# Mixture-of-experts kernel on one Trainium2 core: expert rows weighted at eviction and added into DRAM by scatters, final normalisation on VectorE

## The chip, the cores and the metric

The kernel runs on one core of one Trainium2 chip. The metric is the device time of one execution in microseconds; the median of three runs is 1892.86 us (1890.48 to 1893.2).

## The reference

One layer of a graph network over 1250 nodes of width 1024: a normalised input goes through two graph convolutions and a linear-attention mixer; their sum with the input is x1. Then comes a mixture of experts, and only it is touched by the change:

```
y = layernorm(x1)
logits = y @ router_w.T + router_b;  v, idx = top_k(logits, 2);  w = softmax(v)
for e in range(8):
    cw = sum(where(idx == e, w, 0))
    out += cw * (gelu(y @ w1[e].T + b1[e]) @ w2[e].T + b2[e])
result = x1 + layernorm(out + y) * ln_w + ln_b
```

## The kernel before

Every engine has its own instruction stream, and the streams meet at semaphores. Nodes lie in T = 10 chunks of 128. Before the experts, a loop over the chunks (`f_body`) makes x1 and y, stores y into DRAM rows (`y_rows`) and x1 + ln_b into `x1_d`, and computes the router's logits.

**Placing.** VectorE (DVE) picks the two experts of each node and gives each of the 2500 (node, expert) pairs a slot in one of MOE_GROUPS = 17 groups of 256 slots, each group holding rows of one expert. A product of one-hot matrices on TensorE (PE) turns slots into node numbers, `node_i` (L2001); the number of the expert of each group is `expert_i` (L2006). The two softmax weights are `cw` (L2009 to L2011).

**Groups.** For each group GpSimd (POOL) gathers two tiles of 128 rows of y by an indirect DMA (L683, after a copy of the indices into `gidx`, L680); PE transposes them (`turn`, L761), ScalarE (ACT) and DVE split them into two f16 parts (L1376, L2016). PE makes four blocks f = 0 to 3 of the hidden layer with 24 matmuls each (L1140 to L1142), ACT applies the gelu (L1389) and splits (L1392), DVE makes the low part (L2026); then PE multiplies by the second matrix (L1154 to L1156). In the same group the 4 MB of weights of the next one arrive: SyncE (SP) loads eight 512 KB pieces into four staging buffers (L446), and behind each gelu ACT converts two of them (L1398) and DVE makes their low parts (L2034), which frees the buffers. PE begins block f only when the gelu of block f-2 has been applied, since two PSUM banks hold the blocks in turn. DVE evicts four blocks of the result, scaled and with the expert's bias `b2_bc` added (L2045), into `yo`; POOL stores `yo` into `moe_rows` by two plain DMAs of 512 KB (L698).

**Tail.** With all groups stored, POOL gathers for each chunk the two rows of each node from `moe_rows` (`take`: L714, L717). DVE adds them with weights `cw` to y, which was loaded into `acc` as one 5 MB transfer during the placing (L665, L2070), takes mean and variance (L2075 to L2081), POOL raises the variance to -1/2 (L724), DVE makes the shift (L2086), ACT normalises (L1414), POOL multiplies by ln_w (L728), DVE adds x1 (L2059), and SP stores the result (L464). Gathers run two chunks ahead; POOL takes its steps in the order L724, gathers for chunk c+2, L728.

## Time and profile before

| | |
|---|---|
| median of three runs | 1892.86 us (1890.48 to 1893.2) |
| profiled execution, its own time | 1889.92 us |
| its span, first to last instruction | 1888.4 us |
| busy: PE, DVE, ACT, POOL | 1725.7, 1096.2, 595.9, 491.3 us |
| mean granted clock of PE | 0.96 |

The profiled execution has 1.5 us around its span and is 0.16% below the median. Busy shares are averages over stages with different limits: PE is busy for nearly all of the span up to the last group and not at all behind it.

### The profile page before, as it was taken

How to read it: one execution, taken by the hardware profiler on the slowest of the kernel's cores; microseconds unless marked ns; L12 is line 12 of the kernel's file. 1: busy time of each engine (PE TensorE's matmuls, PEld its weight loads, DVE VectorE, ACT ScalarE, POOL GpSimd, SP SyncE). 2: the span in 40 equal slices, each digit the busy share in tenths (PEclk: the TensorE clock that was granted, in tenths of full speed). 3: DMA queues.
4: the chain of work that ended last, by engine and by line, in shares of the span. 5: the costliest groups of instructions: out<-in, count | busy, mean ns of one | idle time of the engine just before them, and what ended most of it. 6: DMA issues, size and time to landing. Idle time of an engine off the chain costs nothing. (4 is left out here: it accounts for less than half of the span.)

```text
span 1888.4 us, 28973 instructions
## 1 busy us (share of the span) xinstructions
PE 1725.7 (91%) x10116; PEld 956.8 (51%) x10116; DVE 1096.2 (58%) x2072; ACT 595.9 (32%) x816; POOL 491.3 (26%) x511
## 2 busy tenths in 40 slices
PE   7999999999999999999999999999849999999800
PEld 3454444444555544555555444444436666777500
DVE  6766868755676434788743312434457777766365
ACT  4442223223355311333311111100125555555211
POOL 2212111278544376000000000222211111111066
PEclk9999999999999999999999999999969999999955
DMA  6210101201110143102122121322178888888554
GB/s 230 77 61 24 45 23 45 79 24 48 43 45 23 55 168 114 49 23 86 64 91 67 35 67 38 105 91 89 74 288 304 300 303 300 302 304 294 223 177 144
DMA packets 68624, 232.45 MB, mean 123 GB/s; under 512 B 12352, under 2 KB 12608, under 8 KB 68544
## 3 DMA queue, kind: packets, MB, share of 16 engines
q1 hardware_dynamic: 39600, 141.80, 21.4%
q0 software_dynamic: 28944, 89.59, 13.6%
q8 instruction: 49, 0.80, 0.2%
q14 instruction: 31, 0.25, 0.0%
HBM read 187.02 MB, written 44.34 MB: 123 GB/s over the span
## 5 line engine op out<-in xcount | busy, mean ns | idle before, releaser
L751 PE MATMUL ps<-wslot,act_hi 128*128 128x512 f16 x1280 | 486.2, 380 | 2.4 <-DVE act_lo L1487 1.5
L752 PE MATMUL ps<-wslot,act_hi 128*128 128x512 f16 x1280 | 486.1, 380 | 0.0
L753 PE MATMUL ps<-wslot,act_lo 128*128 128x512 f16 x1280 | 485.8, 380 | 0.0
L753 PEld LDWEIGHTS ps<-wslot,act_lo 128*128 128x128 f16 (+1 forms) x1280 | 125.4, 98 | 151.7 <-issue 1.1
L751 PEld LDWEIGHTS ps<-wslot,act_hi 128*128 128x128 f16 (+1 forms) x1280 | 125.4, 98 | 142.4 <-issue 4.1
L752 PEld LDWEIGHTS ps<-wslot,act_hi 128*128 128x128 f16 (+1 forms) x1280 | 125.4, 98 | 139.0 <-issue 0.8
L2034 DVE SCALAR_TENSOR_TENSOR wslot<-stage,wslot 128x1024 f16<-128x1024 f32 x128 | 153.0, 1223 | 52.9 <-ACT wslot L1398 52.1
L525 POOL DMA_INDIRECT bucket_rows<-pay,idx x157 | 167.6, 1068 | 50.5 <-issue 45.1
L1140 PE MATMUL ps<-xT_hi,wslot 128*128 128x256 f16 x544 | 149.1, 274 | 0.0
L1141 PE MATMUL ps<-xT_lo,wslot 128*128 128x256 f16 x544 | 149.0, 274 | 0.0
L1142 PE MATMUL ps<-xT_hi,wslot 128*128 128x256 f16 x544 | 149.0, 274 | 0.0
L1398 ACT ACTIVATE wslot<-stage 128x1024 f16<-128x1024 f32 x128 | 129.9, 1045 | 43.0 <-DMA stage<-in_weights 42.9
L518 POOL TENSOR_TENSOR nrm<-ssq,half_pow 128x8 f32<-128x8 f32 x40 | 78.2, 1955 | 238.1 <-DVE ssq L1683 237.8
L1442 DVE SCALAR_TENSOR_TENSOR wslot<-stage,wslot 128x1024 f16<-128x1024 f32 (+1 forms) x80 | 104.1, 1342 | 11.9 <-ACT wslot L1180 11.8
L1154 PE MATMUL ps<-wslot,gelu_hi 128*128 128x512 f16 x272 | 103.1, 379 | 0.0
L1155 PE MATMUL ps<-wslot,gelu_hi 128*128 128x512 f16 x272 | 103.1, 379 | 0.0
L1156 PE MATMUL ps<-wslot,gelu_lo 128*128 128x512 f16 x272 | 103.1, 379 | 0.0
L698 POOL DMA_DIRECT2D moe_rows<-yo x34 | 19.0, 560 | 311.0 <-DVE yo L2045 308.6
L1180 ACT ACTIVATE wslot<-stage 128x1024 f32 (+1 forms) x80 | 80.0, 1045 | 57.8 <-DMA stage<-in_weights 57.8
L999 PE MATMUL ps<-act_hi,wslot 128*128 128x512 f16 (+1 forms) x384 | 82.5, 339 | 0.0
L1247 ACT ACTIVATE k_hi<-kb 128x512 f16<-128x512 f32 x40 | 25.2, 630 | 180.0 <-DVE kb L1700 180.0
L1087 PE MATMUL ps<-z_hi,adj 128*128 128x512 f16 x200 | 75.8, 379 | 0.0
(298 smaller groups left out, 2866.7 us busy)
## 6 DMA issues: line engine op xcount, KB each, us to landing
stage<-in_weights SPq DMA_DIRECT2D x208, 512.0 KB, 4.9
moe_rows<-yo POOLq DMA_DIRECT2D x34, 512.0 KB
b_bc<-in_b SPq DMA_DIRECT2D x17, 512.0 KB, 6.3
xin<-in_x SPq DMA_DIRECT2D x10, 512.0 KB, 5.8
xin<-in_x POOLq DMA_DIRECT2D x10, 512.0 KB, 5.1
mixed<-mo POOLq DMA_DIRECT2D x10, 512.0 KB, 3.8
xm<-mixed POOLq DMA_DIRECT2D x10, 512.0 KB, 4.4
y<-yb POOLq DMA_DIRECT2D x10, 512.0 KB, 4.2
```

Of the source, the lines that this page charges most:

```text
L525: pool.indirect_dma_start(out=bucket_rows, out_offset=bass.IndirectOffsetOnAxis(ap=idx[:, n:n + 1].bitcast(U32), axis=0), in_=pay[:, n, :] ...
L751: pe.matmul(ps[:, b, :], lh, w_at(s, pos, 0, 0, 512), start=(pos == 0), stop=False)
L752: pe.matmul(ps[:, b, :], lh, w_at(s, pos, 1, 0, 512), start=False, stop=False)
L753: m = pe.matmul(ps[:, b, :], ll, w_at(s, pos, 0, 0, 512), start=False, stop=(pos == KC - 1))
L1140: pe.matmul(o, w_at(slot, k, 0, f * P, P), rh, start=(k == 0), stop=False)
L1141: pe.matmul(o, w_at(slot, k, 0, f * P, P), rl, start=False, stop=False)
L1142: m = pe.matmul(o, w_at(slot, k, 1, f * P, P), rh, start=False, stop=(k == KC - 1))
L1154: pe.matmul(ps[:, 4 + b, :], gh, wh, start=(k == 0), stop=False)
L1155: pe.matmul(ps[:, 4 + b, :], gh, wl, start=False, stop=False)
L1398: act.activation(wslot[:, 8 * (1 - par) + 4 * j + f, 0, :], t, ACT.Copy, scale=SW)\
L1442: dve.scalar_tensor_tensor(at(1), stage[:, j, :], SW, at(0), ALU.mult, ALU.subtract)\
L2034: dve.scalar_tensor_tensor(at(1), t, SW, at(0), ALU.mult, ALU.subtract)\
```

## The change

The rows of the experts are no longer kept in `moe_rows` and gathered back. A second copy of y is stored into `sums` (one more 512 KB store for each chunk, and one for 128 spare rows that the empty slots point to). During the placing DVE also scatters the weights into slots: four products of one-hot matrices and weights (`tile_cw`), 40 more small matmuls on PE, `cw_slot`, `cw_y` and the row numbers `sum_i`; node numbers get one step more. PE, ACT and SP now wait for the second step of `nodes_made`. In each group ACT makes `b2_cw`, the bias times the weight of each slot (two instructions of 128x1024), and DVE's eviction uses the weight and `b2_cw`. POOL adds each tile of `yo` to `sums` with an indirect DMA that accumulates; each waits until the one before has landed. The copies into `gidx` are gone, and POOL's loop over groups is written out. When all have landed, SP loads the ten chunks of the sums; DVE takes the statistics and makes the result in two instructions, (acc - mean) * ln_w and then * rstd + x1. The 5 MB load of `acc` during the placing, the gathers of the tail, ACT's part of the tail and POOL's product are gone.

```
--- before.py
+++ after.py
-        moe_rows = dram("moe_rows", [MOE_TILES * P, D])
+        sum_rows = dram("sums", [NP + P, D])
+        sum_d = sum_rows[0:NP, :].rearrange("(t p) d -> p t d", p=P)
...
-            sp.wait_ge(S["nodes_made"], 1)
+            sp.wait_ge(S["nodes_made"], 2)
...
             sp.dma_start(x1in[:], x1_d).then_inc(S["x_in2"], 16)
+            for h in range(2):
+                sp.wait_ge(S[f"yo_out{h}"], 32 * (MOE_GROUPS // 2 + (1 - h)))
+            for c in range(T):
+                if c == 2:
+                    sp.wait_ge(S["x_in2"], 48)
+                if c > 3:
+                    sp.wait_ge(S[f"x_in{c % 4}"], tail_full(c - 4))
+                sp.dma_start(acc[:, c, :], sum_d[:, c, :]).then_inc(S[f"x_in{c % 4}"], 16)
...
-                pool.dma_start(y_d[:, ds(c, 1), :].rearrange("p a d -> p (a d)"), yb[:, j, :])\
-                    .then_inc(S[f"rows_out{j}"], 16)
+                for rows_d in (y_d, sum_d):
+                    pool.dma_start(rows_d[:, ds(c, 1), :].rearrange("p a d -> p (a d)"), yb[:, j, :])\
+                        .then_inc(S[f"rows_out{j}"], 16)
...
+            pool.dma_start(sum_rows[NP:NP + P, :], yb[:, 1, :]).then_inc(S["rows_out1"], 16)
             for j in range(2):
-                pool.wait_ge(S[f"rows_out{j}"], 16 * T // 2)
+                pool.wait_ge(S[f"rows_out{j}"], 32 * (T // 2) + 16 * j)
             for j in range(2):
                 pool.wait_ge(S[f"res_out{j}"], 16 * T)
-            pool.dma_start(acc[:], y_d).then_inc(S["acc_in"], 16)
...
+            def gather(n):
+
+                if n > 3:
+                    pool.wait_ge(S["x_T"], n - 3)
+                pool.indirect_dma_start(
+                    out=xg[:, n // 2 % 2, n % 2, :], out_offset=None, in_=y_rows,
+                    in_offset=bass.IndirectOffsetOnAxis(ap=node_i[:, n:n + 1].bitcast(U32), axis=0))\
+                    .then_inc(S[f"xg_in{n // 2 % 2}{n % 2}"], 16)
+
+            def add_rows(n):
+
+                g = n // 2
+                pool.wait_ge(S["y_evac"], 2 * n + 2)
+                if n % 2 == 1:
+                    pool.wait_ge(S[f"yo_out{g % 2}"], 32 * (g // 2) + 16)
+                elif n > 0:
+                    pool.wait_ge(S[f"yo_out{1 - g % 2}"], 32 * ((g + 1) // 2))
+                pool.indirect_dma_start(
+                    out=sum_rows, out_offset=bass.IndirectOffsetOnAxis(ap=sum_i[:, n:n + 1].bitcast(U32), axis=0),
+                    in_=yo[:, g % 2, n % 2, :], in_offset=None, compute_op=ALU.add).then_inc(S[f"yo_out{g % 2}"], 16)
+
+            for n in range(4):
+                gather(n)
+            for g in range(MOE_GROUPS):
+                for n in (2 * g, 2 * g + 1):
+                    if n + 4 < MOE_TILES:
+                        gather(n + 4)
+                for n in (2 * g, 2 * g + 1):
+                    add_rows(n)
             pool.wait_ge(S["bias_in"], 16 * 2)
...
+            def end_body(c, j):
                 pool.wait_ge(S["f_var"], T + c + 1)
                 pool.tensor_tensor(rstd[:, j:j + 1], mv[:, j, 1:2], mhalf_pow[:, 0:1], ALU.pow).then_inc(S["f_rstd"], 1)
-                if not last:
-                    take(c + 2, j)
-                pool.wait_ge(S["e_n"], c + 1)
-                pool.tensor_tensor(fin[:, j, :], fin[:, j, :], lnw_bc[:], ALU.mult).then_inc(S["e_w"], 1)
-
...
+            with pool.Fori(0, T // 2) as i:
                 for j in range(2):
-                    end_body(2 * i + j, j, False)
...
+                    end_body(2 * i + j, j)
...
             for k in range(TOP):
                 for t in range(T):
-                    m = pe.matmul(ps[:, 6, 0:MOE_TILES], row_1h[:, k, t, :], tile_1h[:, k, t, :],
+                    m = pe.matmul(ps[:, 6, 0:MOE_TILES], row_1h[:, k, t, :], tile_node[:, k, t, :],
                                   start=(k == 0 and t == 0), stop=(k == TOP - 1 and t == T - 1))
             m.then_inc(S["nodes_ready"], 1)
-            pe.wait_ge(S["nodes_made"], 1)
+            pe.wait_ge(S["r_1h"], 2)
+            for k in range(TOP):
+                for t in range(T):
+                    for part in range(2):
+                        m = pe.matmul(ps[:, 7, 0:MOE_TILES], row_1h[:, k, t, :], tile_cw[:, k, t, part, :],
+                                      start=(k == 0 and t == 0 and part == 0),
+                                      stop=(k == TOP - 1 and t == T - 1 and part == 1))
+            m.then_inc(S["nodes_ready"], 1)
+            pe.wait_ge(S["nodes_made"], 2)
...
                     if not last:
+                        if f == 0:
+                            weigh_bias(g, par)
...
-                if not last:
+                if last:
+                    weigh_bias(g, par)
+                else:
                     turned(g + 1, 1 - par, 1)
+
+            def weigh_bias(g, par):
+
+                act.wait_ge(S[f"b2_in{par}"], 16 * trips(g) + 16)
+                if not (isinstance(g, int) and g == 0):
+                    act.wait_ge(S["y_evac"], 4 * g)
+                settle(act)
+                for h in range(2):
+                    m = act.activation(b2_cw[:, h, :], b2_bc[:, par, :], ACT.Copy, scale=cw_slot[:, ds(2 * g + h, 1)])
+                m.then_inc(S["b2_weighed"], 1)
...
+            act.wait_ge(S["nodes_made"], 2)
             group_loop(act, expert_group)
 
-
...
-            chunk_loop(act, end_body)
...
-                dve.tensor_tensor(tile_1h[:, k], tile_1h[:, k], node_f[:].unsqueeze(2).broadcast_to([P, T, MOE_TILES]),
+                dve.tensor_tensor(tile_node[:, k], tile_1h[:, k], node_f[:].unsqueeze(2).broadcast_to([P, T, MOE_TILES]),
                                   ALU.mult)
             same(row_1h[:], mpos[:, 0], P).then_inc(S["r_1h"], 1)
             dve.wait_ge(S["nodes_ready"], 1)
-            dve.tensor_copy(node_i[:], ps[:, 6, 0:MOE_TILES]).then_inc(S["nodes_made"], 1)
+            then(dve.tensor_copy(slot_node[:], ps[:, 6, 0:MOE_TILES]))
+            dve.tensor_scalar(node_i[:], slot_node[:], -1.0, 0.0, ALU.add, ALU.max).then_inc(S["nodes_made"], 1)
+
+            dve.wait_ge(S["r_exp"], 1)
+            then(dve.tensor_scalar(w2v, ex, 1.0, None, ALU.add))
+            then(dve.reciprocal(cw[:, 0, :], w2v))
+            then(dve.tensor_tensor(cw[:, 1, :], ex, cw[:, 0, :], ALU.mult))
+            then(dve.tensor_tensor(cw[:], cw[:], mpos[:, 2, 0, :].unsqueeze(1).broadcast_to([P, TOP, T]), ALU.mult))
+            then(dve.tensor_copy(cw_part[:, 0], cw[:]))
+            then(dve.tensor_tensor(cw_part[:, 1], cw[:], cw_part[:, 0], ALU.subtract))
+            for part in range(2):
+                for k in range(TOP):
+                    m = dve.tensor_tensor(tile_cw[:, k, :, part, :], tile_1h[:, k],
+                                          cw_part[:, part, k, :].unsqueeze(2).broadcast_to([P, T, MOE_TILES]), ALU.mult)
+            m.then_inc(S["r_1h"], 1)
+            then(dve.tensor_scalar(slot_empty[:], slot_node[:], 0.0, None, ALU.is_equal))
+            then(dve.scalar_tensor_tensor(slot_node[:], slot_empty[:], spare[:, 1:2], slot_node[:], ALU.mult, ALU.add))
+            dve.tensor_scalar(sum_i[:], slot_node[:], -1.0, None, ALU.add)
 
...
             dve.tensor_copy(expert_i[:], mgroup[:, 1, :]).then_inc(S["experts_made"], 1)
 
-            dve.wait_ge(S["r_exp"], 1)
-            then(dve.tensor_scalar(w2v, ex, 1.0, None, ALU.add))
-            then(dve.reciprocal(cw[:, 0, :], w2v))
-            then(dve.tensor_tensor(cw[:, 1, :], ex, cw[:, 0, :], ALU.mult))
-
+            dve.wait_ge(S["nodes_ready"], 2)
+            then(dve.tensor_copy(cw_slot[:], ps[:, 7, 0:MOE_TILES]))
+            dve.tensor_scalar(cw_y[:], cw_slot[:], 1.0 / (SW * SX), None, ALU.mult).then_inc(S["nodes_made"], 1)
...
-                dve.wait_ge(S[f"b2_in{par}"], 16 * trips(g) + 16)
+                dve.wait_ge(S["b2_weighed"], g + 1)
                 if not (isinstance(g, int) and g < 2):
 
                     dve.wait_ge(S[f"yo_out{par}"], 32 * trips(g))
                 for b in range(4):
                     h, hh = b // 2, b % 2
                     dve.wait_ge(S["y_ready"], 4 * g + b + 1)
-                    dve.scalar_tensor_tensor(yo[:, par, h, hh * 512:(hh + 1) * 512], ps[:, 4 + b, :], 1.0 / (SW * SX),
-                                             b2_bc[:, par, hh * 512:(hh + 1) * 512], ALU.mult, ALU.add)\
+                    dve.scalar_tensor_tensor(yo[:, par, h, hh * 512:(hh + 1) * 512], ps[:, 4 + b, :],
+                                             cw_y[:, ds(2 * g + h, 1)], b2_cw[:, h, hh * 512:(hh + 1) * 512],
+                                             ALU.mult, ALU.add)\
                         .then_inc(S["y_evac"], 1)
 
...
-            dve.wait_ge(S["acc_in"], 16)
             dve.wait_ge(S["x_in2"], 48)
 
+            dve.wait_ge(S["bias_in"], 16 * 2)
+
             def finish(c, j):
+                dve.wait_ge(S["f_rstd"], T + c + 1)
+                if c > 1:
+                    dve.wait_ge(S[f"out{j}"], 16 * (c // 2))
+                dve.scalar_tensor_tensor(fin[:, j, :], acc[:, c, :], mv[:, j, 0:1], lnw_bc[:], ALU.subtract, ALU.mult)\
+                    .then_inc(S["e_w"], 1)
                 dve.wait_ge(S["e_w"], c + 1)
-                dve.tensor_tensor(fin[:, j, :], fin[:, j, :], x1in[:, ds(c, 1), :].rearrange("p a d -> p (a d)"),
-                                  ALU.add).then_inc(S["e_x"], 1)
+                dve.scalar_tensor_tensor(fin[:, j, :], fin[:, j, :], rstd[:, j:j + 1], x1in[:, c, :], ALU.mult, ALU.add)\
+                    .then_inc(S["e_x"], 1)
 
             def end_body(c, j, conv):
                 i = c // 2 if isinstance(c, int) else conv + 1
                 a = acc[:, ds(c, 1), :].rearrange("p a d -> p (a d)")
-                for k in range(TOP):
-                    dve.wait_ge(S[f"xg_in{j}{k}"], 16 * i + 16 * (MOE_GROUPS // 2 + 2 - j))
-                for k in range(TOP):
-                    if k == 1:
-                        dve.wait_ge(S["e_sum"], 2 * c + 1)
-                    dve.scalar_tensor_tensor(a, yg[:, j, k, :], cw[:, k, ds(c, 1)], a, ALU.mult, ALU.add)\
-                        .then_inc(S["e_sum"], 1)
-                dve.wait_ge(S["e_sum"], 2 * c + 2)
+                dve.wait_ge(S[f"x_in{c % 4}"], tail_full(c))
                 settle(dve)
                 for hh in range(2):
                     m = dve.bn_stats(stats[:, j, 6 * hh:6 * hh + 6], a[:, hh * 512:(hh + 1) * 512])
...
                 if not (isinstance(c, int) and c == 0):
                     finish(c - 1, 1 - j)
 
-                dve.wait_ge(S["f_rstd"], T + c + 1)
-                dve.tensor_scalar(nmr[:, j:j + 1], mv[:, j, 0:1], rstd[:, j:j + 1], -1.0, ALU.mult, ALU.mult)\
-                    .then_inc(S["e_nmr"], 1)
-
-            chunk_loop(dve, end_body)
+            steps_of(dve, end_body)
```

ACT, in the loop over groups, first the order before (`g` is the gelu's output, `stage` the weights' buffers):

```order
L1392 ACTIVATE gelu_hi<-g_159 128x256 [waits g_gelu]
L1396 ISA
L1398 ACTIVATE wslot<-stage 128x1024 [waits stage_in0]
L1398 ACTIVATE wslot<-stage 128x1024 [waits stage_in1]
L1385 REGISTER_ALU
L1389 ISA [waits g_ready,g_lo]
L1389 ACTIVATE g_159<-ps,b1c 128x256
```

and the order of the changed kernel at the same place:

```order
L1397 ACTIVATE gelu_hi<-g_167 128x256 [waits g_gelu]
L1414 ISA
L1419 ISA [waits b2_in0,y_evac]
L1419 ACTIVATE b_cw<-b_bc,cw_slot 128x1024
L1419 ISA
L1419 ACTIVATE b_cw<-b_bc,cw_slot 128x1024
L1403 ISA
L1405 ACTIVATE wslot<-stage 128x1024 [waits stage_in0]
L1405 ACTIVATE wslot<-stage 128x1024 [waits stage_in1]
L1390 REGISTER_ALU
L1394 ISA [waits g_ready,g_lo]
L1394 ACTIVATE g_167<-ps,b1c 128x256
```

Two activations that write `b_cw` (the program's `b2_cw`), with a wait for the bias and for the last group's eviction, now stand between the split of block 0 and the first conversion, ahead of the gelu of block 1.

POOL, in the loop over groups, before (the two stores of a group and the gathers for the group after the next):

```order
L696 ISA
L698 ISA [waits y_evac]
L698 DMA moe_rows<-yo 128x1024
L696 REGISTER_ALU
L698 ISA [waits y_evac]
L698 DMA moe_rows<-yo 128x1024
L679 ISA
L680 ISA [waits x_T]
L680 COPY gidx<-node_i 128x1
L681 REGISTER_ALU
L683 DMA xg<-y,gidx 128x1024 [waits idx_copied]
```

and in the changed kernel:

```order
L700 DMA xg<-y,node_i 128x1024 [waits x_T] x2
L713 DMA sums<-yo,sum_i 1408x1024 [waits yo_out0,y_evac]
L713 DMA sums<-yo,sum_i 1408x1024 [waits yo_out1,y_evac]
L700 DMA xg<-y,node_i 128x1024 [waits x_T] x2
L713 DMA sums<-yo,sum_i 1408x1024 [waits yo_out1,y_evac]
L713 DMA sums<-yo,sum_i 1408x1024 [waits yo_out0,y_evac]
```

A group's first store became a scatter that waits for the scatter ahead of it, and the second waits for the first; gathers for a later group stand behind that wait.

DVE, the end of the placing, before:

```order
L2001 CAST node_i<-ps 128x34 [waits nodes_ready]
L2004 SCALAR_TENSOR_TENSOR mgroup<-mgroup,msmall 128x17
L2004 SCALAR_TENSOR_TENSOR mgroup<-mgroup,msmall 128x17 [waits rank_step] x6
L2006 CAST expert_i<-mgroup 128x17 [waits rank_step]
L2009 TENSOR_SCALAR sel<-sel 128x10 [waits r_exp]
L2010 RECIPROCAL cw<-sel 128x10 [waits rank_step]
L2011 TENSOR_TENSOR cw<-sel,cw 128x10 [waits rank_step]
```

and in the changed kernel:

```order
L2020 CAST cw_part<-cw 128x20 [waits rank_step]
L2021 TENSOR_TENSOR cw_part<-cw,cw_part 128x20 [waits rank_step]
L2024 TENSOR_TENSOR tile_cw<-tile_1h,cw_part 128x10x34 [waits rank_step]
L2024 TENSOR_TENSOR tile_cw<-tile_1h,cw_part 128x10x34 x3
L2027 TENSOR_SCALAR slot_empty<-slot_node 128x34
L2028 SCALAR_TENSOR_TENSOR slot_node<-slot_empty,spare,slot_node 128x34 [waits rank_step]
L2029 TENSOR_SCALAR sum_i<-slot_node 128x34 [waits rank_step]
L2032 SCALAR_TENSOR_TENSOR mgroup<-mgroup,msmall 128x17
L2032 SCALAR_TENSOR_TENSOR mgroup<-mgroup,msmall 128x17 [waits rank_step] x6
L2034 CAST expert_i<-mgroup 128x17 [waits rank_step]
L2037 COPY cw_slot<-ps 128x34 [waits nodes_ready]
L2038 TENSOR_SCALAR cw_y<-cw_slot 128x34 [waits rank_step]
```

The weights' steps and the four products now stand ahead of the expert numbers, and two steps that wait for PE again stand behind them.

## Rows read from the trace of the kernel before

**Rows 1.** Busy time by stretch: time, us, PE PEld DVE ACT POOL busy (x instructions), PEclk, DMA share, GB/s.

```profile
1401.36:1763.50 362.14, 362.14 (x2553) 253.89 (x2552) 253.78 (x287) 207.96 (x288) 50.24 (x86) 1.00 0.81 288
...
1785.30:1888.40 103.10, 0.00 (x0) 0.00 (x0) 55.27 (x80) 12.40 (x10) 64.56 (x61) 0.51 0.48 163
```

**Rows 2.** Groups of instructions, POOL, 1785.3 to 1889: line, xcount | busy, mean ns | idle before.

```profile
L728 POOL TENSOR_TENSOR fin<-fin,lnw_bc 128x1024 f32<-128x1024 f32 x10 | 24.4, 2436 | 5.3 <-ACT fin L1414 5.1
L717 POOL DMA_INDIRECT yg<-moe_rows,gidx x20 | 23.4, 1172 | 17.1 <-POOL gidx L714 15.7 <-issue 1.4
L714 POOL COPY gidx<-slot_i 128x1 int32 (+1 forms) x20 | 11.3, 563 | 2.8 <-issue 2.7
L724 POOL TENSOR_TENSOR rstd<-mv,mhalf_pow 128x1 f32<-128x1 f32 x10 | 5.7, 572 | 4.3 <-DVE mv L2081 4.3
```

**Rows 3.** Timeline of DVE, the tail: start us, us, engine line op, [idle before <-releaser].

```profile
1782.74 2.54 DVE L2045 SCALAR_TENSOR_TENSOR yo<-ps,b_bc 128x512 f32<-128x512 f32 x4 [6.94 <-PE ps L1156]
...
1836.32 2.75 DVE L2070 SCALAR_TENSOR_TENSOR acc<-yg,cw,acc 128x1024 f32 x2
1839.22 1.29 DVE L2075 BATCH_NORM_STATS2 stats<-acc 128x6 f32 x2 [0.15 <-DVE acc L2070]
1840.65 0.21 DVE L2079 BATCH_NORM_AGGREGATE mv<-stats 128x2 f32<-128x12 f32 x1
1840.90 0.15 DVE L2081 TENSOR_SCALAR mv<-mv 128x1 f32<-128x1 f32 x1
...
1853.03 2.74 DVE L2070 SCALAR_TENSOR_TENSOR acc<-yg,cw,acc 128x1024 f32 x2
...
1880.01 1.23 DVE L2059 TENSOR_TENSOR fin<-fin,x1in 128x1024 f32<-128x1024 f32 x1 [3.91 <-POOL fin L728]
```

**Rows 4.** Timeline of POOL at the last group's end.

```profile
1784.62 0.53 POOL L698 DMA_DIRECT2D moe_rows<-yo  x1 [19.05 <-DVE yo L2045]
```

**Rows 5.** DMA issues: form xcount, KB each, median us from issue to landing.

```profile
stage<-in_weights SPq DMA_DIRECT2D x208, 512.0 KB, 4.9
...
xg<-y,gidx POOLq DMA_INDIRECT x34, 5.1
...
yg<-moe_rows,gidx POOLq DMA_INDIRECT x20, 4.6
```

**Rows 6.** Transfers that write or read moe_rows, 1400 to 1800.

```profile
DMA to landing us min/median/max: 4.1/5.0/5.4
```

**Rows 7.** Timeline of ACT in one group.

```profile
1587.30 0.42 ACT L1392 ACTIVATE gelu_hi<-g 128x256 f16<-128x256 f32 x1
1587.62 1.99 ACT L1398 ACTIVATE wslot<-stage 128x1024 f16<-128x1024 f32 x2
1589.52 0.45 ACT L1389 ACTIVATE g<-ps,b1c 128x256 f32<-128x256 f32 x1
...
1595.83 1.06 ACT L1398 ACTIVATE wslot<-stage 128x1024 f16<-128x1024 f32 x1 [2.71 <-DMA stage<-in_weights]
```

**Rows 8.** Groups of instructions of ACT, shapes apart.

```profile
L1263 ACT ACTIVATE qb<-qs,halfc 128x1024 f32<-128x1024 f32 x10 | 11.5, 1148 | 0.3
```

**Rows 9.** Timeline of PE: the fourth hidden block begins; the next group's transposes.

```profile
1591.59 0.27 PE L1140 MATMUL ps<-xT_hi,wslot 128*128 128x256 f16 x1
...
1605.44 1.04 PE L761 MATMUL ps<-ident,xg 128*128 128x128 f32 x8
```

**Rows 10.** Timeline of DVE at the same group's end.

```profile
1602.20 1.22 DVE L2016 SCALAR_TENSOR_TENSOR xT_lo<-ps,xT_hi 128x1024 f16<-128x1024 f32 x1
```

**Rows 11.** Timeline of DVE and POOL, placing of the tokens.

```profile
1379.19 0.94 DVE L1997 TENSOR_TENSOR tile_1h<-tile_1h,node_f 128x340 f16<-128x340 f16 x2
...
1383.70 0.19 DVE L2001 CAST node_i<-ps 128x34 int32<-128x34 f32 x1 [0.84 <-PE ps L1114]
...
1385.11 1.05 POOL L683 DMA_INDIRECT xg<-y,gidx  x1 [0.88 <-POOL gidx L680]
```

**Rows 12.** Timeline of PE, second group's first transposes.

```profile
1399.63 1.94 PE L761 MATMUL ps<-ident,xg 128*128 128x128 f32 x8 [2.55 <-DVE xT_lo L2016]
```

More of the change, by code:

```diff
@@ L260, in program @@
         iota_m = w("iota_m", [P, P])
+        spare = w("spare", [P, 4])
+        slot_node = w("slot_node", [P, MOE_TILES])
+        slot_empty = w("slot_empty", [P, MOE_TILES])
         row_1h = w("row_1h", [P, TOP, T, P], F16)
         tile_1h = w("tile_1h", [P, TOP, T, MOE_TILES], F16)
+        tile_node = w("tile_node", [P, TOP, T, MOE_TILES], F16)
+        tile_cw = w("tile_cw", [P, TOP, T, 2, MOE_TILES], F16)
+        cw = w("cw", [P, TOP, T])
+        cw_part = w("cw_part", [P, 2, TOP, T], F16)
+        slot_i = w("slot_i", [P, TOP, T], I32)
         assert w.at <= r_adj + 4 * 6 * D
@@ L285, in program @@
         stage2 = w("stage2", [P, 2, D])
+        b2_cw = w("b2_cw", [P, 2, D])
         x1in = put("x1in", [P, T, D], F32, r_slot + 2 * 4 * 4096)
@@ L332, in stage_full, with tail_full @@
             return 16 * (4 * (batch - 1) + i + 1)
+        def tail_full(c):
+            return (32 if c % 4 == 3 else 48) + 16 * (c // 4 + 1)
         def settle(eng):
@@ L670, in _ @@
             pool.wait_ge(S["nodes_made"], 1)
-            def gather(g, par):
-                for h in range(2):
-                    n = 2 * g + h
-                    b = 2 * par + h
-                    if not (isinstance(g, int) and g < 2):
-                        pool.wait_ge(S["x_T"], n - 3)
-                    pool.tensor_copy(gidx[:, b, :], node_i[:, ds(n, 1)]).then_inc(S["idx_copied"], 1)
-                    pool.wait_ge(S["idx_copied"], n + 1)
-                    settle(pool)
-                    pool.indirect_dma_start(
-                        out=xg[:, par, h, :], out_offset=None, in_=y_rows,
-                        in_offset=bass.IndirectOffsetOnAxis(ap=gidx[:, b, :].bitcast(U32), axis=0))\
-                        .then_inc(S[f"xg_in{par}{h}"], 16)
@@ L688, in _ @@
-            gather(0, 0)
-            gather(1, 1)
-            def group_move(g, par, ahead=True):
-                if ahead:
-                    gather(g + 2, par)
-                for h in range(2):
-                    pool.wait_ge(S["y_evac"], 4 * g + 2 * h + 2)
-                    settle(pool)
-                    pool.dma_start(moe_rows[ds(256 * g + P * h, P), :], yo[:, par, h, :]).then_inc(S[f"yo_out{par}"], 16)
-            with pool.Fori(0, MOE_GROUPS // 2 - 1) as i:
-                group_move(2 * i, 0)
-                group_move(2 * i + 1, 1)
@@ L722, in end_body @@
-            def end_body(c, j, last):
+            def gather(n):
[15 more added lines that the diff above has]
+                    in_=yo[:, g % 2, n % 2, :], in_offset=None, compute_op=ALU.add).then_inc(S[f"yo_out{g % 2}"], 16)
@@ L727, in end_body @@
-                pool.wait_ge(S["e_n"], c + 1)
-                pool.tensor_tensor(fin[:, j, :], fin[:, j, :], lnw_bc[:], ALU.mult).then_inc(S["e_w"], 1)
-            take(0, 0)
-            take(1, 1)
-            with pool.Fori(0, T // 2 - 1) as i:
+            with pool.Fori(0, T // 2) as i:
                 for j in range(2):
-                    end_body(2 * i + j, j, False)
-            end_body(T - 2, 0, True)
-            end_body(T - 1, 1, True)
+                    end_body(2 * i + j, j)
@@ L1405, in _ @@
             act.wait_ge(S["experts_made"], 1)
+            act.wait_ge(S["nodes_made"], 2)
             group_loop(act, expert_group)
-            def end_body(c, j, conv):
-                act.wait_ge(S["e_nmr"], c + 1)
-                if not (isinstance(c, int) and c < 2):
-                    act.wait_ge(S[f"out{j}"], 16 * (conv + 1))
-                settle(act)
-                act.activation(fin[:, j, :], acc[:, ds(c, 1), :].rearrange("p a d -> p (a d)"), ACT.Identity,
-                               scale=rstd[:, j:j + 1], bias=nmr[:, j:j + 1]).then_inc(S["e_n"], 1)
-            chunk_loop(act, end_body)
         @block.vector
@@ L1937, in _ @@
             then(dve.memset(reset[:, :, 0], 0.0))
+            dve.tensor_copy(spare[:, 1:2], spare[:, 0:1].bitcast(I32))
             then(dve.tensor_scalar(mpos[:, 2, 0, :], node_f[:], float(N), None, ALU.is_lt))
-            then(dve.tensor_tensor(node_f[:], node_f[:], mpos[:, 2, 0, :], ALU.mult))
+            then(dve.scalar_tensor_tensor(node_f[:], node_f[:], 1.0, mpos[:, 2, 0, :], ALU.add, ALU.mult))
             dve.wait_ge(S["f_lg"], T)
```

34 lines of the change are left out of this document (10 added, 24 removed).

## The prediction

> **What bounds the kernel now.** I read the stretches first, then the timeline of each, since a bound differs from stretch to stretch. From the first matmul of the first group to the end of the sixteenth, 362 us, PE is busy in all of the time at the full clock, and the DMA engines at 0.81 [rows 1]: a group takes 362.14/16 = 22.6 us, and anything that other engines do is hidden so long as it ends in time. Behind the last group lie 103.1 us in which PE does nothing [rows 1]. There POOL sets the pace: per chunk two index copies, two gathers, a power and a product, 2 x 0.56 + 2 x 1.17 + 0.57 + 2.44 = 6.5 us busy, with waits between a copy and its gather [rows 2], and two chunks of DVE lie 1853.03 - 1836.32 = 16.7 us apart [rows 3], 8.4 us each. So PE bounds the groups and POOL the tail; the profiled execution is 1889.9 us, 0.16% under the median of the runs.
>
> **The tail.** Removed are all four of POOL's steps but the power, ACT's step, DVE's two weighted adds and its shift. What is left per chunk is DVE's: statistics from 1839.22 to 1841.05, 1.83 us, and two three-operand instructions on 1024 columns, of which the weighted adds are the nearest rows, a pair in 2.75 us with the hand-over [rows 3]; 4.6 us for both, and the power (0.57 us on POOL [rows 2]) lies beside the chunk before. Ten chunks take 46 us, and the last one waits for its power, 0.7 us more.
>
> Ahead of them comes a new chain. The last eviction begins at 1782.74 and takes 2.54 us [rows 3]; POOL issued its first store at 1784.62 [rows 4], and there the first of two scatters starts, the second when it has landed. No row shows an accumulating transfer. Below, it costs what an indirect transfer of the same 512 KB does in the quiet tail, 4.6 us to landing [rows 5]; above, that and a store of 5.0 us one behind the other, 9.6 us [rows 5, 6]. I take 6.1: it must read 512 KB more than a copy, and at 288 GB/s for a share of 0.81, so 356 GB/s for all engines [rows 1], that is 1.5 us; it is nearer to the lower end since a copy, too, reads and writes in one stream. Two scatters end at 1796.8. Then a chunk of the sums is loaded, 4.9 us as for a weights' piece [rows 5], to 1801.7; the others follow faster than DVE takes them. DVE ends at 1801.7 + 46.7 = 1848.4. From DVE's last instruction to the end of the span were 1888.4 - 1881.2 = 7.2 us [rows 1, 3], and stay: 1855.6. **The tail gives 33 us** (26 with scatters of 9.6, 36 with 4.6).
>
> The Trainium skill speaks against the cheap end: Collectives: The Full Stack, section "The bandwidth ceiling: the fold count and why AG ≠ RS ≠ AR", says that a transfer with an add emits two reads for each chunk on the same ring and so runs at half the rate of a copy. Were a scatter no dearer than a gather [rows 5], with no lateness in the groups below, the sum would come to 1889.9 - 36 - 2.5 + 11 = 1862; by that rule, worked out at the rate above, it comes to the 1875 that follows. No row here shows an add.
>
> **The groups.** ACT gets two activations of 128x1024 with a scale from memory in each group. The nearest row is one with an operand from memory, 1.15 us [rows 8]; plain conversions take 2 in 1.99 [rows 7]. So 2.3 us (2.0 to 2.5). They stand ahead of the conversions of block 0, so everything behind them on ACT moves by 2.3: the gelu of block 1, six conversions, and through these DVE's low parts and SP's loads into the freed buffers. Two consumers matter. First, PE begins the fourth block when the gelu of block 1 is done, which was at 1589.52 + 0.45 = 1589.97 [rows 7], and that block began at 1591.59 [rows 9]: 1.6 us of cover for 2.3 us, so PE stalls 0.7. Second, PE begins the next group's transposes (1605.44 [rows 9]) when DVE has split the last tile behind its last low part, at 1602.20 + 1.22 = 1603.42 [rows 10]: 2.0 us of cover, so 0.3 too little, and more if the weights come late. They already do: ACT waits 2.7 us for a piece in this group [rows 7], so the shift passes on in full.
>
> The scatters make it later. Each reads 512 KB more, 3.0 us of all engines per group, on top of 0.81 x 22.6 = 18.3 [rows 1]. The second now starts when the first has landed, so it and the two gathers behind it fall together with the loads of the weights' second half. I take 1.0 us of lateness, a third of 3.0, since the scatters run in only part of the time in which the weights do; the ends are 0 and 3.0. A group grows by the larger of 0.7 and 0.3 + 1.0, 1.3 us (0.7 to 3.3); 16 groups carry it (the last converts nothing): **21 us lost** (11 to 53). POOL's index copies go, 0.2 us each and the wait for them, but nobody waited there. DVE's eviction takes its factor from memory instead of a constant; it stays off PE's path. The second store of y per chunk runs ahead of the groups, where POOL and the engines have room; the spare rows' store stands behind the last x1 store, and nobody waits for it but POOL's next, early wait. I count both as nothing; were the cover gone, 11 issues of 0.5 us [rows 4] would cost 6.
>
> **The start.** PE's first transposes now wait for the second step of the nodes. From 1383.70 [rows 11] DVE runs 21 short instructions of some 0.24 us with the hand-over (0.19 for one [rows 11]) and four products (0.47 each [rows 11]): 6.9 us, to 1390.6. The gathers no longer share the engines with the 5 MB load, and without copies they are issued a microsecond apart, so both tiles lie there by then (the first was issued at 1385.11 [rows 11], plus 5.1 [rows 5], less 0.8 for the copy). Two transposes of 1.94 us [rows 12] and the splits, 1.22 on DVE [rows 10] and about as much on ACT, put the next transposes at 1397.1 instead of 1399.63 [rows 12]: **2.5 us gained** (0 to 5, since SP's first load waits for the same step).
>
> **Sum.** 1889.9 - 33 - 2.5 + 21 = 1875.4 against the profiled execution, which lay somewhat low; half of its distance to the median added, 1877 us.
>
> **Rivals.**
> A, the groups stay hidden. If the two activations take 2.0 us and the lateness is nothing, a group grows by 0.4 and costs 6: 1889.9 - 36 - 2.5 + 6 = 1857. For it speaks that the DMA engines are idle in a fifth of the time [rows 1], against it ACT's wait for weights [rows 7].
> B, the DMA engines become the bound of the groups, and it is slower. If an adding scatter holds the engines E longer than a copy, a group needs 18.3 + 2E. That passes my 23.9 at E = 2.8, and it eats the 35.5 us of tail and start when a group grows by 35.5/16 = 2.2, at E = 3.3. At E = 4.5 (the add at a quarter of the rate), a group takes 27.3 and the kernel 1889.9 - 33 - 2.5 + 75 = 1929. Nothing in the profile excludes it, as it has no adding transfer; the 1.5 us that I took speaks against it.
> C, the chain of scatters bounds the groups. They are strictly serial, and POOL issues two gathers (1.05 us each [rows 11]) between pairs: a group cannot be shorter than 2 x landing + 2.1, so from a landing of 10.3 us on POOL sets the period. At 11 us it is 24.1, 24 us for 16 groups, and the tail gives 10 us less: 1889.9 - 23 - 2.5 + 24 = 1888, no change. Under load a gather takes 5.1 [rows 5], so it needs twice that.
>
> **Chances.** My forecast 0.56, A 0.2, B 0.14, C 0.1. What a measurement here can tell from no change is 0.2%, 3.8 us: below 1889 is faster, above 1896.6 slower. The forecast's own range, with a lateness of 0 to 2.0 us (11 to 37 us for the groups) and scatters of 4.6 to 6.1, is 1864 to 1893: 0.53 faster, 0.03 within. A is faster. B is slower but for a sliver: 0.13, and 0.01 within. C splits 0.05 faster, 0.03 within, 0.02 slower. In all 0.78, 0.07, 0.15. The range 1856 to 1892 takes in the forecast, A and the better half of C.
>
> **What would show it.** Right: the tail behind the last eviction some 70 us with DVE at 4.6 us per chunk; in each group PE idle at the fourth block by about 0.7 us, with the gelu of block 1 as releaser, and a group at 23.9; DMA share near 0.9 in the groups; scatters landing in 6 us. Wrong: scatters landing above 10 us, a share near 1.0 there, or PE idle at the transposes for a tile or for weights by more than 2 us per group (B or C); or no idle PE at all (A).

## The result: slower, and where the time went

The changed kernel takes 1913.6 us (median, 1911.51 to 1917.49); beside it the kernel before took 1891.67 (1888.4 to 1893.2). The ratio is 1.0121, interval 1.0096 to 1.0145. I had said 1877 and faster. The profiled execution of the change has a span of 1910.1 us.

The stretches of the changed kernel, in the columns of [rows 1]: the groups, and behind them the tail from the last eviction's end.

```profile
1400.90:1823.50 422.60, 378.19 (x2561) 255.97 (x2560) 253.72 (x286) 243.64 (x320) 91.63 (x58) 0.98 0.80 251
...
1844.60:1910.10 65.50, 0.00 (x0) 0.00 (x0) 40.74 (x60) 0.00 (x0) 16.34 (x12) 0.52 0.52 176
```

The tail fell from 103.1 us [rows 1] to 65.6 (from 1841.79 + 2.73, below, to 1910.1). The groups rose from 362 to 423, and PE, which had been busy in all of that time, now idles for 44 us and is busy for 16 us longer. DMA engines were not fuller on average: 0.80 against 0.81.

The tail is as it was planned. POOL and DVE of the changed kernel there (start, us, engine, line, operation, idle before and what ended it):

```profile
1844.42 1.55 POOL L713 DMA_INDIRECT sums<-yo,sum_i  x1 [6.85 <-DVE yo L2071]
1851.13 1.55 POOL L713 DMA_INDIRECT sums<-yo,sum_i  x1 [5.16 <-DMA sums<-yo,sum_i]
```

```profile
1841.79 2.73 DVE L2071 SCALAR_TENSOR_TENSOR yo<-ps,cw_y,b_cw 128x512 f32<-128x512 f32 x4 [6.96 <-PE ps L1161]
1860.75 1.29 DVE L2101 BATCH_NORM_STATS2 stats<-acc 128x6 f32<-128x512 f32 x2 [16.23 <-DMA acc<-sums]
...
1877.00 1.28 DVE L2101 BATCH_NORM_STATS2 stats<-acc 128x6 f32<-128x512 f32 x2
...
1881.27 1.28 DVE L2101 BATCH_NORM_STATS2 stats<-acc 128x6 f32<-128x512 f32 x2
...
1903.96 1.28 DVE L2092 SCALAR_TENSOR_TENSOR fin<-fin,rstd,x1in 128x1024 f32<-128x1024 f32 x1
```

The scatters stand 6.71 us apart, DVE has its first sums 9.6 us after the second began, a chunk takes 4.27 us where it took 8.4, and DVE is done with all ten 44.5 us after it began.

What PE waited for in the groups of the changed kernel (waited for: us in total, times, longest):

```profile
PE ps L758 <- DVE xT_lo L2042: 33.9, 14, 4.1
PE ps L1145 <- ACT g L1394: 5.9, 16, 0.4
PE ps L1159 <- DVE gelu_lo L2052: 4.2, 6, 1.7
```

Three quarters of the idle time stands at the next group's transposes (L758), which wait for DVE's split; DVE comes late because ACT does, and ACT waits for weights. The waits of DVE for ACT's conversions and of ACT for weights, of the changed kernel and then of the kernel before:

```profile
DVE wslot L2060 <- ACT wslot L1405: 137.1, 72, 4.3
ACT wslot L1405 <- DMA stage<-in_weights: 93.5, 55, 4.4
```

```profile
DVE wslot L2034 <- ACT wslot L1398: 52.1, 58, 2.8
ACT wslot L1398 <- DMA stage<-in_weights: 42.9, 37, 2.7
```

ACT's waits for weights grew by 50.6 us. Weights' pieces, from issue to landing in the groups, of the changed kernel and of the kernel before:

```profile
DMA to landing us min/median/max: 3.6/6.5/10.9
```

```profile
DMA to landing us min/median/max: 3.5/5.2/6.0
```

The scatters landed in 5.9 to 11.2 us there, 6.2 in the median:

```profile
DMA to landing us min/median/max: 5.9/6.2/11.2
```

Of the 16 us by which PE's busy time grew about half is clock: 0.98 granted over 422.6 us is a loss of some 8.5. Behind some of the longer waits the clock is low for some us, as in this stretch of the changed kernel, which follows a wait of 2.9 us (columns of [rows 1]; 0.53 is the level of 1.2 GHz nearly throughout), and eight transposes take up to 1.75 us, not 1.04 [rows 9]. Behind other waits as long the clock stays at 1.00, as behind the one of 3.1 us shown first below, after which the transposes take 1.09.

```profile
1585.00:1588.00 3.00, 3.00 (x15) 2.62 (x16) 2.54 (x4) 0.94 (x1) 1.50 (x1) 0.53 0.65 232
```

```profile
1558.28 1.09 PE L758 MATMUL ps<-ident,xg 128*128 128x128 f32 x8 [3.13 <-DVE xT_lo L2042]
...
1744.14 1.09 PE L758 MATMUL ps<-ident,xg 128*128 128x128 f32 x8 [1.70 <-DVE xT_lo L2042]
...
1771.85 1.75 PE L758 MATMUL ps<-ident,xg 128*128 128x128 f32 x8 [4.13 <-DVE xT_lo L2042]
```

The other half comes with the number of waits. These are single groups at the full clock (columns of [rows 1]): one of the kernel before, in which PE waits for nothing; one of the kernel with eight buffers below, with one wait; two of the changed kernel, with two and with three waits. PE's busy time in a group rises from 22.58 to 22.75, 22.98 and 23.16 us, so each wait brings some 0.2 us of busy time beside its idle time; for 14 + 16 + 6 = 36 waits that is some 7 us.

```profile
1448.21:1470.79 22.58, 22.58 (x162) 15.87 (x160) 15.89 (x19) 12.95 (x18) 3.49 (x7) 1.00 0.86 303
```

```profile
1448.12:1471.26 23.14, 22.75 (x162) 15.78 (x160) 15.82 (x19) 14.84 (x20) 6.21 (x5) 1.00 0.92 289
```

```profile
1451.12:1478.40 27.28, 22.98 (x162) 15.71 (x160) 15.94 (x19) 15.28 (x20) 6.76 (x4) 1.00 0.82 261
1532.20:1559.21 27.01, 23.16 (x163) 15.62 (x160) 15.96 (x19) 15.27 (x20) 7.86 (x4) 1.00 0.80 252
```

The first gelu of the kernel before and of the changed kernel:

```profile
1406.04 0.47 ACT L1389 ACTIVATE g<-ps,b1c 128x256 f32<-128x256 f32 x1 [3.34 <-PE ps L1142]
```

```profile
1405.03 0.47 ACT L1394 ACTIVATE g<-ps,b1c 128x256 f32<-128x256 f32 x1 [2.99 <-PE ps L1147]
```

So the first gelu to the last eviction took 1841.79 - 1405.03 = 436.8 us against 1782.74 - 1406.04 = 376.7: 60 us more, 3.75 per group, where I had counted 1.3. Three causes were weighed: the DMA engines are full (my rival B), the serial chain of scatters is late (C), or the weights' landing is late for a reason of its own. The trace alone does not part them, so they were tried apart.

### The profile page after: what moved, and what is told of

Same layout as the page of the kernel before. It is cut to its first block, busy times and chain, and to the rows that moved or that the text cites. A ratio compares the mean times of both kernels' runs of the same rounds, so it can differ in the third digit from the quotient of the medians.

```text
span 1910.1 us, 28693 instructions
## 1 busy us (share of the span) xinstructions
PE 1743.3 (91%) x10156; PEld 959.4 (50%) x10156; DVE 1076.3 (56%) x2066; ACT 621.0 (33%) x840; POOL 492.3 (26%) x438
## 4 chain that ended last, share of the span: by engine, by line
PE 64%; DMA 11%; DVE 9%; issue 7%; ACT 5%; POOL 3%; DVEq 0%; ACTq 0%; SPq 0%; POOLq 0%
PE ps L748 13%; PE ps L749 13%; PE ps L750 13%; DMA stage<-in_weights 7%; PE ps L996 4%; PE ps L758 2%; PE ps L1084 2%; PE ps L1085 2%; PE ps L975 2%; PE ps L980 2%; ACT wslot L1405 2%; DVE wslot L2060 2%; POOL bucket_rows L546 2%; PE ps L807 1%; PE ps L948 1%
## 5 line engine op out<-in xcount | busy, mean ns | idle before, releaser
L1145 PE MATMUL ps<-xT_hi,wslot 128*128 128x256 f16 x544 | 152.0, 279 | 6.3 <-ACT g L1394 5.9
L1147 PE MATMUL ps<-xT_hi,wslot 128*128 128x256 f16 x544 | 151.3, 278 | 0.0
L713 POOL DMA_INDIRECT sums<-yo,sum_i x34 | 59.4, 1747 | 348.2 <-DVE yo L2071 251.6
L1161 PE MATMUL ps<-wslot,gelu_lo 128*128 128x512 f16 x272 | 103.1, 379 | 0.0
L1160 PE MATMUL ps<-wslot,gelu_hi 128*128 128x512 f16 x272 | 103.1, 379 | 0.0
L1452 DVE SCALAR_TENSOR_TENSOR wslot<-stage,wslot 128x1024 f16<-128x1024 f32 (+1 forms) x80 | 94.3, 1219 | 11.9 <-ACT wslot L1185 11.8
L758 PE MATMUL ps<-ident,xg 128*128 128x128 f32 x272 | 40.6, 298 | 38.8 <-DVE xT_lo L2042 36.4
```

What stands on the lines that cost most here:

```text
L1145: pe.matmul(o, w_at(slot, k, 0, f * P, P), rh, start=(k == 0), stop=False)
L1147: m = pe.matmul(o, w_at(slot, k, 1, f * P, P), rh, start=False, stop=(k == KC - 1))
L1160: pe.matmul(ps[:, 4 + b, :], gh, wl, start=False, stop=False)
```

## The experiments

**The final normalisation alone.** The kernel before, with DVE's two three-operand instructions in place of ACT's step and POOL's product; the gathers stay.

```
-                pool.tensor_tensor(fin[:, j, :], fin[:, j, :], lnw_bc[:], ALU.mult).then_inc(S["e_w"], 1)
+                dve.scalar_tensor_tensor(fin[:, j, :], acc[:, c, :], mv[:, j, 0:1], lnw_bc[:], ALU.subtract, ALU.mult)
...
+                dve.scalar_tensor_tensor(fin[:, j, :], fin[:, j, :], rstd[:, j:j + 1], x1in[:, c, :], ALU.mult, ALU.add)
```

> The kernel before, with only the final normalisation of the change: two three-operand DVE instructions; the gathers of the expert rows and the weighted adds stay. DVE then has 2.75 + 1.83 + some 2.6 us per chunk, 7.2, and POOL 4.1 instead of 6.5. If the tail's gain comes from taking ACT and POOL out of the chain, a chunk takes 7.2 to 7.5 us instead of 8.4 and the kernel 1880 to 1885. If POOL's gathers bound the tail, it stays at 1890 to 1894. If most of the tail's 37 us came from this part, 1865 or less.

1884.24 us, ratio 0.9962 (0.9952 to 0.9973): 7 us, the first of the three cases. Two chunks there lie 1861.92 - 1846.60 = 15.3 us apart, 7.7 each:

```profile
1846.60 2.60 DVE L2065 SCALAR_TENSOR_TENSOR acc<-yg,cw,acc 128x1024 f32<-128x1024 f32 x2 [0.73 <-DMA yg<-moe_rows,gidx]
...
1861.92 2.60 DVE L2065 SCALAR_TENSOR_TENSOR acc<-yg,cw,acc 128x1024 f32<-128x1024 f32 x2
```

Seven of the tail's 37 us belong to this part; the other 30 come with the sums in DRAM.

**The two activations alone.** The kernel before with two more activations per group where the change has them.

```
+                        if f == 0:
+                            act.wait_ge(S[f"b2_in{par}"], 16 * trips(g) + 16)
+                            for h in range(2):
+                                act.activation(b2_cw[:, h, :], b2_bc[:, par, :], ACT.Copy, scale=mhalf_pow[:, h:h + 1])
```

> The kernel before with two activations of 128x1024 added in each group where the changed kernel has them (their output is read by nobody); no scatter, no new tail. Theory 'collision' (the second scatter and the two gathers behind it land on the second half of the next group's weights, which arrive late; the two activations only use up the cover): the activations alone make PE wait 0.4 to 0.7 us at the fourth hidden block, 16 times, so 1897 to 1904 us, and weights' pieces land as before (5.2 us median). Rival 'shift' (the 2.2 us that ACT runs late is by itself most of the 3.8 us that a group grew): 1930 us or more. Rival 'add' (the second read of the accumulating transfer is the cost): 1892 to 1904, like collision.

1902.34 us, ratio 1.0052 (1.0032 to 1.0072), some 10 us. PE waits at the fourth block in each group as foreseen, by 0.35 us rather than 0.7, and hardly at the transposes; so the shift of ACT by itself is not the loss:

```profile
PE ps L1141 <- ACT g L1390: 5.6, 16, 0.4
PE ps L762 <- DVE xT_lo L2021: 2.5, 1, 2.5
```

**No add.** The changed kernel, its scatters overwriting; the sum over experts is left out.

```
-                    in_=yo[:, g % 2, n % 2, :], in_offset=None, compute_op=ALU.add)
+                    in_=yo[:, g % 2, n % 2, :], in_offset=None)
```

> The changed kernel with its scatters overwriting the rows of the sums instead of adding to them (the sum over experts is left out); all else, the chain of waits too, is kept. Collision: the transfers have the same order and place and are only somewhat shorter, so a group gains 1 to 1.5 us: 1890 to 1900. Add: the group falls back to 23.3 us, 1913 - 16 x 3 = 1865. Shift: no change, 1910 to 1915.

1864.5 us, ratio 0.9856 (0.9839 to 0.9873), where the theory of the add had it and 25 us below the range of a collision. Nothing but the add went, and 49 us with it. What an add costs by itself shows in the quiet tails (columns of [rows 1]): the changed kernel, first scatter; and the kernel without the add.

```profile
1844.40:1851.10 6.70, 0.00 (x0) 0.00 (x0) 0.12 (x1) 0.00 (x0) 1.55 (x1) 0.71 0.50 78
```

```profile
1799.60:1803.70 4.10, 0.06 (x1) 0.00 (x0) 0.99 (x2) 0.00 (x0) 0.94 (x2) 1.00 0.32 128
```

Both move 0.52 MB by the rate. The add holds all engines for 6.70 x 0.50 = 3.35 us, the overwrite for 4.10 x 0.32 = 1.31: 2.0 us more, where I had taken 1.5. What the Trainium skill states (Collectives: The Full Stack, "The bandwidth ceiling: the fold count and why AG ≠ RS ≠ AR") is of a ReduceScatter between cores: its add reads two sources, and it runs at half the rate of an AllGather. The sign is the same for this scatter; the factor here is 1.6 in time to landing and 2.6 in engine time.

**What of the add it is: its lateness or its traffic.** To the kernel without the add, first a POOL addition of 2.4 us between a group's two scatters; then, instead, a gather of 512 KB ahead of each scatter.

```
+                    pool.tensor_tensor(dly[:], dly[:], lnw_bc[:], ALU.add).then_inc(S["delayed"], 1)
+                    pool.wait_ge(S["delayed"], g + 2)
```

> The changed kernel with scatters that overwrite (the sum over experts is left out), and with a product-free GpSimd addition on 1024 columns (about 2.4 us) between the landing of a group's first scatter and the issue of its second, so that the second scatter and the gathers start as late as with the add. Theory 'occupancy' (the add is dear because an adding transfer holds the DMA engines 3.3 us instead of 1.3): within 8 us of the 1864 without the delay. Rival 'lateness' (it is dear because its later landing moves the second scatter and the gathers onto the weights): 1885 or more.

1879.59 us, ratio 0.9934 (0.9912 to 0.9957), 15 us above the kernel without the add.

```
+                pool.indirect_dma_start(
+                    out=dly[:], out_offset=None, in_=y_rows,
+                    in_offset=bass.IndirectOffsetOnAxis(ap=node_i[:, n:n + 1].bitcast(U32), axis=0))\
+                    .then_inc(S["delayed"], 16)
```

> The changed kernel with scatters that overwrite (the sum over experts is left out), and one more gather of 512 KB into a scratch tile ahead of each scatter, on the same queue: the second read as a transfer of its own. Occupancy: 1.4 us of all engines more per scatter, two thirds of what the add takes, so two thirds of the 49 us that the add cost come back: 1890 to 1900. Rival, that an add costs more than its bytes by some other way (latency of each row's read and write): 1865 to 1875.

1921.82 us, ratio 1.0172 (1.0155 to 1.0189), 57 us above it and even slower than the change. PE's largest wait there is again the split:

```profile
PE ps L766 <- DVE xT_lo L2050: 32.5, 14, 3.4
```

So 2.4 us of lateness alone cost a part, 15 of the add's 49 us, and a gather at that place costs more than the add does. The gather is more traffic and also one more issue and wait of POOL ahead of each scatter, and the two were not tried apart. Both results lie outside what either theory had asked for, and left open which resource it is.

**Other orders.** Each undoes a collision in the changed kernel. The gathers between a group's two scatters:

```
+            gather(4)
+            gather(5)
             for g in range(MOE_GROUPS):
...
+                add_rows(2 * g)
+                for n in (2 * g + 6, 2 * g + 7):
+                    if n < MOE_TILES:
+                        gather(n)
+                add_rows(2 * g + 1)
```

> The changed kernel with the two gathers for a later group issued between the first and the second scatter of a group, so that they don't stand behind the wait for the first to land. Collision: gathers land in 5 to 7 us instead of 9.6, the weights' pieces nearer to 5.5 than to 6.5 us median, a group 1.5 to 2 us shorter: 1880 to 1890. Add and shift: within 8 us of 1913.

1886.15 us, ratio 0.9966 (0.9953 to 0.998), 27 us under the change. The two activations behind the group's last split:

```
-                        if f == 0:
-                            weigh_bias(g, par)
...
                     turned(g + 1, 1 - par, 1)
+                weigh_bias(g, par)
```

> The changed kernel with ACT's two activations moved to the end of a group, behind its last split, where ACT waits for PE; nothing else moves. Shift: nearly all of the groups' loss is gone, 1855 to 1862. Collision: the chain of weights gets 2.2 us of cover back, but late pieces stay (landing 6 us or more): 1875 to 1885. Add: 1895 to 1905, the 0.4 us at the fourth block and part of the cover.

1875.46 us, ratio 0.9906 (0.9875 to 0.9937), 38 us under it; both times lie where the theory of a collision had them. Both edits at once:

> Both moves together: gathers ahead of the second scatter, and ACT's two activations at the end of a group. Theory 'cover' (three things eat one cover of 2 us ahead of the next group's transposes: ACT's shift, the longer transfers of the adds and their place among the weights; each counts only for what lies beyond the cover): the groups are nearly back at 22.6 us, of the 27 and 38 us that the moves gave alone only what was lost can come back, so 1853 to 1862, with PE's wait at the transposes under 0.5 us per group. Rival 'sum' (each costs its own share): 1913 - 27 - 38 = 1848 or less.

1876.46 us, ratio 0.993 (0.9914 to 0.9947): no better than the second alone, against both expectations. And both, with the second scatter held back until three quarters of the next weights are converted:

```
+                    if g + 1 < MOE_GROUPS - 1:
+                        pool.wait_ge(S["w_lo"], 8 * (DENSE + 1) + 8 * (g + 1) + 6)
```

> Both moves, and the second scatter of a group held back until six of the eight weight pieces of the following group have been converted. Cover: the weights' second half lands as in the kernel before (5.2 us median), 1850 to 1858, up to 5 us below the run with both moves alone. Rival, that the chain of scatters becomes the bound once the second one is late: 1865 or more.

1868.91 us, ratio 0.9883 (0.9861 to 0.9906), in the rival's range; but what PE waits for is still DVE's split, 13.4 us in all, so the rival's reason is not shown. All these beat the kernel before, but none comes to the 1850 that the tail's gain allows. With both moves the engines were 0.89 busy from 1410 to 1790, so I took them for the bound:

```profile
1410.00:1790.00 380.00, 359.63 (x2501) 247.70 (x2499) 250.62 (x282) 237.25 (x311) 84.34 (x59) 1.00 0.89 274
```

**Are the engines full?** Both moves, with the bias of a group loaded into one partition instead of 128 from the third group on, so that their bias is left out.

```
+                rows_in = P if isinstance(g, int) and g == 0 else 1
+                sp.dma_start(b2_bc[0:rows_in, 1 - par, :], b2[ds(e, 1), :].rearrange("a d -> (a d)").partition_broadcast(rows_in))
```

> The kernel with both moves (gathers between the scatters, bias weighed at the group's end), with the bias of a group loaded into one partition instead of 128 from the third group on, so the bias of those groups is left out. That takes 512 KB of writes per group off the DMA engines, some 1.5 us of them. If what is left there is the engines being full (0.91 busy, 22.2 us of a group of 24.4), the groups shrink by 0.7 to 1.4 us and the kernel comes to 1853 to 1866. If it is the order of the transfers (the serial second scatter and the gathers in front of the weights), it stays at 1871 to 1878.

1873.88 us, ratio 0.9902 (0.9877 to 0.9927); its interval meets that of both moves. The engines' share fell to 0.84 and the time stayed:

```profile
1410.00:1790.00 380.00, 358.07 (x2495) 245.47 (x2494) 250.01 (x281) 236.92 (x311) 85.35 (x59) 1.00 0.84 253
```

ACT still waited 96.4 us for weights. The 10 us and more that full engines would have given back did not come, which speaks against rival B: it is not how much the engines carry.

**More room for weights.** A group's eight pieces pass through a ring of four buffers, so each buffer must be freed and filled again within a group, and a piece can be asked for only half a group ahead. The change frees the 40 KB per partition in which y lay during the groups; four more buffers fit there.

```
+        stage4 = put("stage4", [P, 4, D], F32, r2)
...
-                        buf = (2 * i + j) % 4
-                        if not (isinstance(g, int) and g == 0 and i < 2):
-                            sp.wait_ge(S["w_lo"], 8 * g + 8 * (DENSE + 1) + 2 * i + j - 3)
+                        buf = 2 * i + j
+                        if not (isinstance(g, int) and g == 0):
+                            sp.wait_ge(S["w_lo"], 8 * g + 8 * DENSE + buf + 1)
```

> The changed kernel with eight staging buffers for the weights instead of four (the new ones in the room that the 5 MB of y took in the kernel before, free in the groups now), so a piece is asked for a whole group ahead instead of half of one. All transfers, all of ACT's work and the order of scatters and gathers stay. 'ring': the lost time is weights' pieces that land late (10.9 us instead of 6 at worst) in a ring that has room for half a group; then the lateness at the transposes goes but for ACT's shift, a group grows by 0.4 to 1 us over 22.6 and the kernel comes to 1858 to 1872, with ACT's wait for pieces under 20 us in all. 'full': the engines' 22.3 us of transfers do not fit into a group whatever the order; then groups stay above 24 us and the kernel above 1880. 'chain': scatters and gathers are what is late; no gain, 1900 or more.

1861.71 us, ratio 0.9842 (0.9824 to 0.9861): 52 us faster than the change, from which it differs in nothing else. ACT's list of waits has no row for weights any more, though a piece now takes longer to land, 9.5 us in the median:

```profile
DMA to landing us min/median/max: 3.5/9.5/12.8
```

PE's waits there are those of the activations' place, and two for a tile:

```profile
PE ps L1146 <- ACT g L1395: 6.0, 16, 0.4
PE ps L759 <- DMA xg<-y,node_i: 1.4, 2, 0.9
```

The same eight buffers with both moves:

> The kernel with both moves (gathers between the scatters, bias weighed at the group's end) and with eight staging buffers. 'ring': a group is back at 22.6 to 23.0 us, the kernel 1845 to 1856, faster than all others here. 'full': 0.91 busy engines keep it at 1868 to 1878, as with four buffers. 'chain': what is late are tiles behind the scatters; PE waits for xg or their splits as before, 1868 or more.

**1849.31 us, ratio 0.9776 (0.9759 to 0.9792)**, the fastest kernel here. PE waits for nothing in the groups, at the full clock, with the engines at 0.91:

```profile
1400.90:1760.00 359.10, 359.10 (x2537) 251.68 (x2536) 252.47 (x286) 235.83 (x319) 86.36 (x58) 1.00 0.91 293
```

```profile
1402.96 0.47 ACT L1397 ACTIVATE g<-ps,b1c 128x256 f32<-128x256 f32 x1 [3.29 <-PE ps L1150]
```

```profile
1779.67 2.73 DVE L2071 SCALAR_TENSOR_TENSOR yo<-ps,cw_y,b_cw 128x512 f32<-128x512 f32 x4 [6.91 <-PE ps L1164]
```

From its first gelu, 1402.96, to its last eviction, 1779.67, it takes 376.7 us, what the kernel before takes; the adds are all in it and cost nothing. It is then the tail's 37.5 and the start's 3.1 below the profiled execution of before: 1889.9 - 37.5 - 3.1 = 1849.3.

## Why the prediction was wrong

- **The tail**: 33 us foretold, 103.1 - 65.6 = 37.5 measured. DVE took 44.5 us instead of 46.7, and from its end to that of the span 1910.1 - 1905.24 = 4.9 us pass instead of 7.2; that makes the difference of 4.5. The scatters, 6.7 us instead of 6.1, were made up by a quicker load of the sums.
- **The start**: 2.5 us foretold, 1.0 measured to the first gelu (1405.03 against 1406.04), 3.1 in the fastest kernel (1402.96). Inside the bounds, but not sized better than that: in the traces of all kernels with the changed start the first gelu begins between 1400.0 and 1406.0, in the three with the start of before between 1406.0 and 1408.9.
- **The fourth block**: 0.7 us foretold, 0.37 measured (5.9 over 16). Mechanism right, half the size; the two activations took 2.17 us, not 2.3.
- **The groups, where it failed.** The step is "I take 1.0 us of lateness, a third of 3.0, since the scatters run in only part of the time in which the weights do". I sized the lateness by the engines' time. That time was not far off: 0.91 x 22.6 = 20.6 us per group in the fastest kernel, 2.3 over the 18.3 of before, where I had counted 3.0. But lateness at the transposes does not follow from it, nor from the median landing alone. It follows from when a piece can be asked for: with four buffers the ring is filled twice in a group and had no slack left for pieces that land 1.3 us later in the median and 4.9 at the worst; with eight, pieces land later still and PE doesn't wait for them. The row was there: ACT waited for a piece already [rows 7]. I used it to pass the activations' shift on and not to pass the later landing on; its 37 waits of 42.9 us would have said how little slack was left. A wait of 2.1 us per group at the transposes came out of it (33.9 over 16). In the terms of the sum, PE idles for 44.4/16 = 2.8 us per group where I had 0.3 + 1.0, so the lateness was some 2.5 and not 1.0. That is still inside its ends of 0 and 3.0; two terms that the sum did not have took the group beyond them.
- **The clock was no term at all.** Behind some waits PE ran at 1.2 GHz for a while, some 8.5 us in sum. Without it the loss of 60 us would have been some 52, just inside my outer bound of 53. The 0.2 us of busy time that each wait brings was no term either, some 7 us in all.
- **The rivals.** B had foretold a slower kernel, and PE's wait of over 2 us at the transposes, which I had named as a sign of B or C, came true. B's mechanism did not: 0.80 busy engines are no bound, less traffic changed nothing, and with 0.91 in the fastest kernel PE waits for nothing. C didn't either: landing took 6.2 us in the median, not 10.3, with eight buffers alone the chain stays as it is and PE waits for a tile by 1.4 us in all, and in the fastest kernel the scatters landed in 9.1 with no loss.

What is left open: how the lateness is shared among the add, the activations and the chain. Apart, the add's removal gives 49 us, the activations' move 38, the gathers' move 27, and these don't add up: both moves together are no better than the second. Why is not shown. How late a piece lands does not settle it. With the gathers moved and then with the activations moved, the pieces' landings were as below; the second is the faster kernel by 11 us.

```profile
DMA to landing us min/median/max: 3.6/5.4/8.9
```

```profile
DMA to landing us min/median/max: 3.4/6.9/11.8
```

## What to carry to other kernels

Where an engine already waits for a prefetched piece, a transfer that makes landings later can cost time though the DMA engines are idle in a part of it, here a fifth; look at how far ahead the ring of buffers can ask, not only at how busy the engines are. When a change frees memory, look first at whether the ring can have it: here that alone turned 1.2% of loss into 1.6% of gain, and with both moves into 2.2%. A stall of PE can also bring the slow clock behind it, here some 8.5 us on top of 44.

## What the runs showed of the hardware

In the quiet tails an adding indirect transfer of 128 rows of 4 KB kept the engines busy 2.6 times as long as an overwriting one (3.35 against 1.31 us) and landed after some 6.7 us instead of 4.1, by the next issue, which waits for it. POOL was busy with its issue for 1.55 us each; with an overwriting one for less, in the tail of the kernel without the add:

```profile
1799.55 0.96 POOL L713 DMA_INDIRECT sums<-yo,sum_i  x1 [8.85 <-DVE yo L2071]
1803.67 0.96 POOL L713 DMA_INDIRECT sums<-yo,sum_i  x1 [3.16 <-DMA sums<-yo,sum_i]
```

A gather of 512 KB ahead of each overwriting scatter cost 57 us, more than the add with its 49. Why it is dearer was not tried.
